# Experts' weights spread by DMA instead of by TensorE, queries moved in fewer runs, and the side engines' work reordered

## The diff under test

- The experts' weights: TensorE's 128 spreading matmuls, ScalarE's 128 copies and the `pick` matrix go. The weights of a group are turned (8 rows instead of 16), copied to `wT`, stored to DRAM, and each expert's row is loaded back into all 128 partitions by a broadcast DMA, experts 0 and 1 by SyncE's queue, 2 to 7 by ScalarE's. `wb` has two buffers. VectorE's multiplication of expert e moves from slot 4e+7 to slot 4e+9 (expert 1: slot 12), GpSimd's addition by two slots too.
- The queries: the tokens of x are laid out in another order (four quarter loads and stores instead of one), so that a DMA to `q_rows` writes two sequences' runs side by side where it wrote one; the DMAs to `q_rows` stay 16 a group.
- ScalarE makes the high half in five more slots (VectorE in five fewer); the next group's layer norm, one low half and GpSimd's inverse root move by some slots; three small VectorE operations behind the routing go.
- At the start the loads of x and the weights are shared by SyncE's and ScalarE's queues, group 1's values are projected earlier, and the last store is shared too.

```diff
+    Q_SPREAD = 16 * 4 * 2
+    QUARTERS = [(half, odd_pair, 2 * odd_pair + (half + odd_pair) % 2) for half in range(2) for odd_pair in range(2)]
+    ROWS_MOVED = 16 * len(QUARTERS)
-             (1, NORM1), (1, XN1), (0, V_OUT), (0, V_MOVE), (1, TURN_C), (1, K_OUT), (1, TURN_X), (1, Q_OUT)]
+             (0, V_OUT), (1, NORM1), (0, V_MOVE), (1, TURN_C), (1, XN1), (1, K_OUT), (1, TURN_X), (1, Q_OUT)]
-    ACT_HI = [slot for slot in range(0, U, 2) if slot != EXP]
+    ACT_HI = [slot for slot in range(U) if slot % 2 == 0 and slot != EXP or slot in (NORM1, NORM1 + 2, NORM2 + 1, NORM2 + 3, NORM2 + 5)]
-    x_v = x.rearrange("(g r b) s d -> g (b s) r d", r=PAIRS, b=2)
+    x_v = x.rearrange("(g n q) s d -> g s q n d", n=PAIRS // 2, q=4)
...
+        def spread_q(eng, half, placed):
+            for part in (2 * half, 2 * half + 1):
+                for b in range(2):
+                    row = S * PARTS * DH * b + S * DH * part
+                    to = f32(q_rows[row:row + S * DH].rearrange("p j r m -> p j (r m)"))
+                    src = f32((q_hi, q_lo)[half][:, b, :, :].rearrange("p r k -> p (r k)"))
+                    if b:
+                        eng.dma_start(to.rearrange("p j (n m) -> p j n m", n=2)[:, :, :, SEQ:3 * SEQ], src).then_inc(placed, 16)
+                    else:
+                        for at, r, n in ((0, 0, 1), (7, 1, 1), (3, 2, 2)):
+                            eng.dma_start(to[:, :, SEQ * at:SEQ * (at + n)], src[:, SEQ * r:SEQ * (r + n)]).then_inc(placed, 16)
...
         # sync, front, slot Q_OUT + 1
                     sp.wait_ge(q_hi_ready, g + 1)
-                    sp.wait_ge(q_lo_ready, g + 1)
-                    spread(sp, 0, q_rows_of, q_placed)
+                    spread_q(sp, 0, q_placed)
                     if begun(g, 2):
-                        spread(sp, 1, q_rows_of, q_placed)
+                        sp.wait_ge(q_lo_ready, g + 1)
+                        spread_q(sp, 1, q_placed)
...
         # sync
+            def spread_weight(g, odd, e):
+                if begun(g):
+                    sp.wait_ge(prod_ready, E * g + e - 1)
+                sp.dma_start(wb[:, e % 2, :], w_dram[odd, e:e + 1, :].broadcast_to([P, TOK])).then_inc(wb_loaded[e % 2], 16)
             def experts(g, odd, slot):
+                if slot == W_TURN + 2:
+                    sp.wait_ge(wT_ready, g + 1)
+                    sp.dma_start(w_dram[odd], wT[:]).then_inc(w_stored, 16)
+                    sp.wait_ge(w_stored, 16 * (g + 1))
+                    spread_weight(g, odd, 0)
+                    spread_weight(g, odd, 1)
...
         # scalar
-            def spread_weight(g, e):
-                act.wait_ge(wb_made, E * g + e + 1)
-                if e or begun(g):
-                    act.wait_ge(prod_ready, E * g + e)
-                nc.scalar.copy(wb[:], p_y[:, (e + 1) % 2, :]).then_inc(wb_ready, 1)
+            def spread_weight(g, odd, e):
+                act.wait_ge(prod_ready, E * g + e - 1)
+                act.dma_start(wb[:, e % 2, :], w_dram[odd, e:e + 1, :].broadcast_to([P, TOK])).then_inc(wb_loaded[e % 2], 16)
             def experts(g, odd, slot):
-                if slot % CH == 2:
-                    if slot > CH:
-                        spread_weight(g, slot // CH - 1)
-                    elif begun(g):
-                        spread_weight(g - 1, E - 1)
+                if slot % CH == 3 and slot // CH >= 2:
+                    spread_weight(g, odd, slot // CH)
...
         # vector
-                if slot % CH == 3:
-                    if slot > CH:
-                        weigh(g, slot // CH - 1)
+                if slot == EXP:
+                    weigh(g, 1)
+                elif slot % CH == 1 and slot != EXP + 1:
+                    if slot > 2 * CH:
+                        weigh(g, slot // CH - 2)
                     elif not first:
-                        weigh(g - 1, E - 1)
+                        weigh(g - 1, E - 2 + slot // CH)
...
         # tensor
-                if c == 0 and (e or begun(g)):
-                    pe.wait_ge(wb_ready, E * g + e)
+                if c == 0 and (e >= 2 or begun(g)):
+                    pe.wait_ge(prod_ready, E * g + e - 1)
...
-            def spread_weight(g, e):
-                if e == 0:
-                    pe.wait_ge(wT_ready, g + 1)
-                if e or begun(g):
-                    pe.wait_ge(prod_ready, E * g + e)
-                nc.tensor.matmul(p_y[:, (e + 1) % 2, :], pick[:, e, :], wT[:], start=True, stop=True).then_inc(wb_made, 1)
```

More of the change, by code:

```diff
@@ L143, in build @@
         x2_lo = sb("x2_lo", [P, 2, TOK], F32R)
-        wT = sb("wT", [P, TOK], F32R)
+        wT = sb("wT", [E, TOK])
+        w_dram = nc.dram_tensor("w_dram", [2, E, TOK], F32).ap()
         logit_max = sb("logit_max", [P, PAIRS])
@@ L165, in build @@
         h_lo = sb("h_lo", [P, NH, TOK], F32R)
-        wb = sb("wb", [P, TOK])
+        wb = sb("wb", [P, 2, TOK])
         prod = sb("prod", [P, 2, TOK])
@@ L237, in build @@
         wT_turned = sem("wT_turned")
-        round_done = sem("round_done")
         compared = sem("compared")
         wT_ready = sem("wT_ready")
-        wb_made = sem("wb_made")
-        wb_ready = sem("wb_ready")
+        w_stored = sem("w_stored")
+        wb_loaded = [sem(f"wb_loaded_{k}") for k in (0, 1)]
         up_done = sem("up_done")
@@ L322, in x_bank @@
         def x_bank(g):
-            return p_t[:] if begun(g) else p_y[:, 0, :]
+            return p_t[:] if begun(g, 2) else p_y[:, g, :]
         def o_bank(g, r):
@@ L338, in q_moves, with q_parts, of_quarter @@
         def q_moves(n):
-            return (S * n - min(n, 2)) * SPREAD
+            return (S * n - min(n, 2)) * Q_SPREAD
+        def spread_q(eng, half, placed):
[9 more added lines that the diff above has]
+                            eng.dma_start(to[:, :, SEQ * at:SEQ * (at + n)], src[:, SEQ * r:SEQ * (r + n)]).then_inc(placed, 16)
+        def q_parts(to, blocks, quarters):
+            return ((to[:, 0, 0:2, :], blocks[:, 0:8:7, :]), (to[:, 0, 2:4, :], blocks[:, 3:5, :]),
+                    (to[:, 1].rearrange("p (n r) k -> p n (r k)", r=2), quarters[:, :, SEQ:3 * SEQ]))
+        def of_quarter(rows, half, odd_pair):
+            return rows[SEQ * half:SEQ * (half + 1)].rearrange("p (n r) d -> p r n d", r=2)[:, odd_pair]
         def k_rows_of(s, b, part, rows):
             return k_rows[rows, :, s, :, :], (k_hi, k_lo)[part % 2]
-        def q_rows_of(s, b, part, rows):
-            return q_rows[rows, :, :, SEQ * b:SEQ * b + SEQ], (q_hi, q_lo)[part // 2]
         def begun(g, n=1):
@@ L354, in _ @@
         def _(sp):
[L355 to L358, removed]
+            for half, odd_pair, q in QUARTERS[0:2]:
+                sp.dma_start(of_quarter(x_in[:, 0], half, odd_pair), x_v[0][:, q]).then_inc(x_loaded, 16)
+            sp.dma_start(w_raw[:, 0, :], wk).then_inc(w_loaded, 16)
             def load_c(g):
                 if begun(g, 4):
-                    sp.wait_ge(stored, 16 * (g - 3))
+                    sp.wait_ge(stored, ROWS_MOVED * (g - 3))
                 sp.dma_start(c_in[:], c_v[g]).then_inc(c_loaded, 16)
@@ L369, in load_x @@
                     sp.wait_ge(x1_ready, PAIRS * (g - 1))
-                sp.dma_start(x_in[:, odd], x_v[g]).then_inc(x_loaded, 16)
+                for half, odd_pair, q in QUARTERS:
+                    sp.dma_start(of_quarter(x_in[:, odd], half, odd_pair), x_v[g][:, q]).then_inc(x_loaded, 16)
             def front(g, odd, slot):
@@ L419, in front @@
                     if not begun(g):
-                        sp.wait_ge(pick_ready, 1)
+                        sp.wait_ge(w_turned, 1)
                         for e, end, raw in raw_down():
@@ L429, in store @@
                 sp.wait_ge(out_ready, g + 1)
-                sp.dma_start(o_v[g], o_sb[:]).then_inc(stored, 16)
-            def experts(g, odd, slot):
+                for half, odd_pair, q in QUARTERS[0:2 if g == G - 1 else 4]:
+                    sp.dma_start(o_v[g][:, q], of_quarter(o_sb[:], half, odd_pair)).then_inc(stored, 16)
+            def spread_weight(g, odd, e):
+                if begun(g):
+                    sp.wait_ge(prod_ready, E * g + e - 1)
+                sp.dma_start(wb[:, e % 2, :], w_dram[odd, e:e + 1, :].broadcast_to([P, TOK])).then_inc(wb_loaded[e % 2], 16)
+            def experts(g, odd, slot):
+                if slot == W_TURN + 2:
[4 more added lines that the diff above has]
+                    spread_weight(g, odd, 1)
                 if slot == OUT + 1 and begun(g):
@@ L437, in drain @@
                 store(g - 1)
-                sp.wait_ge(stored, 16 * G)
+                sp.wait_ge(stored, ROWS_MOVED * G)
             by_group(sp, front, back, experts, drain)
@@ L463, in front @@
             def front(g, odd, slot):
-                if slot == NORM1:
+                if slot == (NORM1 + 1 if begun(g, 2) else NORM1):
                     inv_root(g, 0)
@@ L517, in experts @@
```

(66 more changed lines are left out.)

76 lines of the change are left out of this document (21 added, 55 removed).

## What the kernel has to compute

```python
def _L0_xattn_ref(q, k, v, Wq, Wk, Wv):          # 16 heads, head width 8
    qp = relu(einsum('bnd,od->bno', q, Wq)); kp, vp likewise
    E = NORM * einsum('bqhd,bkhd->bhqk', qh, kh)
    out = einsum('bhqk,bkhd->bqhd', softmax(E), vh)

def _L0_ffn_ref(x, router_w, up_w, down_w):      # E = 8, K = 4, H = 512
    routing_weights = softmax(einsum('bsd,de->bse', x, router_w))
    topk_weights, topk_indices = top_k(routing_weights, K)
    topk_weights = topk_weights / sum(topk_weights)
    h = gelu(einsum('bsd,edh->bseh', x, up_w))
    expert_outputs = einsum('bseh,ehd->bsed', h, down_w)
    output = sum over the K picked experts of topk_weights * expert_outputs

x = x + _L0_xattn_ref(_layernorm(x), ctx_1024, ctx_1024, Wq, Wk, Wv)
x = x + _L0_ffn_ref(_layernorm(x), router_w, up_w, down_w)
```

## Where the time went without the edit

| | before |
|---|---|
| median of 3 runs (lowest to highest) | 1149.01 us (1144.27 to 1154.07) |
| the profiled execution: its time / span | 1144.68 / 1142.9 us |
| TensorE (PE) busy | 1109.3 us, 97% |
| VectorE (DVE) busy | 958.0 us, 84% |
| ScalarE (ACT) busy | 687.9 us, 60% |
| GpSimd (POOL) busy | 691.3 us, 60% |
| DMA moved | 55.97 MB in 131200 packets |
| chain that ended last | PE 89%, DVE 5%, SP's queue 2% |

### One profiled run, no edit

How to read it: one execution, slowest core, us unless ns; L and a number is a source line. 1 busy time by engine, 2 the same in 40 slices (tenths; PEclk the granted TensorE clock), 3 DMA queues, 4 the chain that set the end, 5 groups by cost and what they waited for, 6 DMA issues and landing times.

```text
span 1142.9 us, 18909 instructions
## 1 busy us (share of the span) xinstructions
PE 1109.3 (97%) x6107; PEld 926.3 (81%) x6107; DVE 958.0 (84%) x1939; ACT 687.9 (60%) x1111; POOL 691.3 (60%) x561
## 2 busy tenths in 40 slices
PE   4889999999999999999999999999999999999998
PEld 4778788887888888788887888888788888878876
DVE  6678888988889888888988888798888988887877
ACT  2336565666656656665666656566665656666564
POOL 6244665747657484755748566584765748476673
PEclk7899999999999999999999999999999999999999
DMA  8732714436362443625235361443636243350000
GB/s 170 135 72 38 60 30 49 39 54 58 47 52 29 52 45 47 65 38 49 34 54 51 46 64 26 51 38 56 56 47 50 32 56 40 48 46 11 1 10 10
DMA packets 131200, 55.97 MB, mean 49 GB/s; under 512 B 84384, under 2 KB 129824, under 8 KB 131104
## 3 DMA queue, kind: packets, MB, share of 16 engines
q1 hardware_dynamic: 129760, 53.18, 38.7%
q0 software_dynamic: 768, 1.07, 0.9%
q10 hardware_dynamic: 576, 0.52, 0.3%
HBM read 12.78 MB, written 4.19 MB: 15 GB/s over the span
## 4 chain that ended last, share of the span: by engine, by line
PE 89%; DVE 5%; SPq 2%; issue 2%; POOL 1%; DMA 1%; ACT 1%; DVEq 0%; POOLq 0%
PE p_u L933 11%; PE p_y L933 10%; PE p_u L935 10%; PE p_u L934 10%; PE p_y L935 10%; PE p_y L934 10%; PE p_m L1064 9%; PE p_s L1043 5%; PE p_s L1025 4%; PE p_y L1115 2%; PE p_t L939 2%; SPq L336 2%; PE p_t L935 1%; PE p_t L934 1%; PE p_t L933 1%
## 5 line engine op out<-in xcount | busy, mean ns | idle before, releaser
L525 POOL TENSOR_TENSOR h_lo<-h_full,h_hi 128x512 fp32r<-128x512 f32 x256 | 342.1, 1344 | 256.5 <-DVE h_hi L894 246.9
L616 ACT ACTIVATE h_full<-p_u 128x512 f32<-128x512 f32 x512 | 306.8, 599 | 309.1 <-PE p_u L935 298.0
L897 DVE TENSOR_TENSOR h_lo<-h_full,h_hi 128x512 fp32r<-128x512 f32 x256 | 225.0, 884 | 48.0 <-ACT h_hi L621 44.5
L933 PE MATMUL p_u<-x_hi,up_hi 128*128 128x512 f32 x512 | 215.6, 421 | 1.3 <-ACT h_hi L621 1.3
L933 PE MATMUL p_y<-h_hi,dn_hi 128*128 128x512 f32 x512 | 205.4, 401 | 1.7 <-POOL h_lo L525 0.6
L935 PE MATMUL p_u<-x_hi,up_lo 128*128 128x512 f32 x512 | 202.0, 395 | 0.0
L935 PE MATMUL p_y<-h_hi,dn_lo 128*128 128x512 f32 x512 | 201.8, 394 | 0.0
L934 PE MATMUL p_u<-x_lo,up_hi 128*128 128x512 f32 x512 | 201.4, 393 | 0.0
L934 PE MATMUL p_y<-h_lo,dn_hi 128*128 128x512 f32 x512 | 201.1, 393 | 0.0
L894 DVE CAST h_hi<-h_full 128x512 fp32r<-128x512 f32 x272 | 159.8, 588 | 22.3 <-ACT h_full L616 18.8
L621 ACT ACTIVATE h_hi<-p_u 128x512 fp32r<-128x512 f32 x240 | 143.1, 596 | 0.0
(11 more groups left out here) (153 smaller groups left out, 1618.3 us busy)
## 6 DMA issues: line engine op xcount, KB each, us to landing
k_rows<-k_hi SPq DMA_DIRECT2D x124, 64.0 KB
k_rows<-k_lo SPq DMA_DIRECT2D x124, 64.0 KB
q_rows<-q_hi SPq DMA_DIRECT2D x120, 64.0 KB
q_rows<-q_lo SPq DMA_DIRECT2D x120, 64.0 KB
x_in<-in_x_dram SPq DMA_DIRECT2D x16, 256.0 KB, 9.4
c_in<-in_ctx_dram SPq DMA_DIRECT2D x16, 256.0 KB, 9.2
v_rows<-v_sb SPq DMA_DIRECT2D x64, 64.0 KB, 5.5
out_dram<-c_in SPq DMA_DIRECT2D x16, 256.0 KB, 6.9
```

Of the source, the lines that this page charges most:

```text
L525: nc.gpsimd.tensor_tensor(h_lo[:, slot % NH, :], h_full[:, slot % NH, :], f32(h_hi[:, slot % NH, :]), ALU.subtract).then_inc(h_lo_pool, 1)
L616: nc.scalar.activation(h_full[:, slot % NH, :], p_u[:, slot % 2, :], ACT.Gelu_apprx_tanh).then_inc(h_full_ready, 1)
L897: nc.vector.tensor_tensor(h_lo[:, slot % NH, :], h_full[:, slot % NH, :], f32(h_hi[:, slot % NH, :]), ALU.subtract).then_inc(h_lo_dve, 1)
L933: nc.tensor.matmul(out, lhs_hi, rhs_hi, start=start, stop=False)
```

## Expected

The prediction took TensorE to bound the kernel where the change acts: 1149 - 30 (spreading matmuls) - 5 (start) - 1 (end) = 1113 us, with a range of 1103 to 1127 us.

## Timing with the edit

| | before | after |
|---|---|---|
| median of 6 runs (lowest to highest) | 1148.97 us (1144.27 to 1157.02) | 1121.84 us (1119.73 to 1123.62) |
| the profiled execution: its time / span | 1144.68 / 1142.9 us | 1123.19 / 1121.5 us |

A forecast was written before the change was run, and what follows sets the result against it.

The forecast's parts named there:

- TensorE bounds the kernel, so a step gets shorter by what leaves TensorE, as the others have slack: In the steps: TensorE, busy 65.89 of 66.00 us, sets the length; removed work shortens it unless others make TensorE wait.
- 128 matmuls at 0.235 us are 30 us, 1.9 us a step: In the steps: one spreading matmul per expert and group leaves TensorE, counted by start-to-start distance; 30 us in all.
- VectorE and ScalarE keep their slack: In the steps: ScalarE loses eight copies, gains five high halves and six DMA issues; both keep slack at about 64 us.
- The weights' loads land in time: In the steps: eight 256 KB loads, each issued about six slots, 12 us, ahead of use, which should hide them.
- The way to be slower that was named: In every step: weight or context loads land late, TensorE waits 3 us, 1161 us in all; slower by over 1%: 0.03.
- The start gets 4 to 6 us shorter: At the start: longer runs, and high halves sent before low ones are made, take 4 to 6 us off.
- the chain over SyncE's query moves: At the start: the last chain runs over these moves, 20.4 us from 17.84 to their landing at 38.2.
- The end gains under 1 us, from one matmul less and the split store: At the end: one matmul goes and the store is split, for a gain of under 1 us.

## Review

### Why the time fell, and where the prediction was right or wrong

The change took 27.1 us off (1148.97 to 1121.84 us). The gain is in the steps behind the first, each 1.92 us shorter (67.72 to 65.80). Two things had to happen together for that: the spreading of the experts' weights leaves TensorE and ScalarE for DMA, and VectorE, ScalarE and GpSimd do their work in an order that doesn't keep TensorE waiting. With the side engines' old order and the matmuls gone a step took 67.66 us; with the new order in the old kernel it took 67.41; with both, 65.80. A third kernel takes the gain further apart: the changed one with eight matmuls of no use put in near the places of the old ones took 66.68 us a step. So, added one after the other, the order gave 0.31 us, everything else but the matmuls 0.73, and the matmuls 0.88. What makes up the 0.73 us (ScalarE's copies gone, later multiplications, another layout of the queries) wasn't separated. With the old order the matmuls are worth 0.20 and the rest nothing (67.86 us with the matmuls put in, against 67.72 in the old kernel).

- **TensorE bounds the kernel, so a step gets shorter by what leaves TensorE, as the others have slack: wrong, and this is the step that failed.** The sum of busy times (65.89 of 66.00 us) couldn't show the small waits, and slack over a whole step isn't slack at one slot. (That busy time was also read from a window of 66.00 us, which is not a whole step.) With the side engines' order put back the kernel took 1150.9 us, 29 more, though TensorE had no spreading matmul. With that order 126 matmuls more or less are worth 3.7 us; with the new one they are worth 17.0.
- **128 matmuls at 0.235 us are 30 us, 1.9 us a step: the size came out by two errors that cancel.** The spacing was right: most of the slots that lost a matmul lost 0.22 to 0.24 us. But they add up to 1.69 us a step, three other slots lost 0.91, and five grew by 0.60. That the sum comes so near is luck: with other places for the side engines' work the same matmuls were worth 0.20 us a step, and at best 0.88.
- **VectorE and ScalarE keep their slack: missed what mattered.** The prediction counted the five high halves, which are worth 6.5 us when put back alone. The moved low half of slot 18 is worth 25.3 us when put back alone and isn't in the prediction at all. There VectorE makes it, with its wait for ScalarE, ahead of the second layer norm's last statistics, and the normalised rows that TensorE needs in slot 22 come 2.5 us later; 1.1 us of these are an operation that ran beside one of GpSimd's. With all of the old order put back, which costs 29 us, TensorE waits elsewhere, for GpSimd's low halves in slots 13 and 24 (0.39 and 0.46 us a step), and slot 22 is only 0.16 us longer. So it is the order as a whole that counts, and no single wait of it.
- **The weights' loads land in time: right.** They took 3.8 us (median) from issue to landing, and TensorE's waits in the steps name no DMA. It rests on the queries' longer runs: with the old layout the kernel took 1169.0 us, 47 more, with the queries landing late and the granted clock at 0.963 instead of 0.988. The way to be slower that was named (loads late behind other traffic) was real, and the layout is what kept it away.
- **The start gets 4 to 6 us shorter: wrong in sign.** It got 5.9 us longer. The step that failed is that the chain over SyncE's query moves would set the start: those of group 0 left the chain, but a key move that landed 15.9 us after its issue took their place, and the first scores came at 41.0 us instead of 38.3. TensorE waits 2.0 us instead of 11.0 for the router's weights, but 5.9 for the normalised tokens' low half, 5.0 for the values and 5.2 for group 1's queries, of which the last landed 14.7 us after its issue. This last wait is most of the loss: the slot it stands in grew by 4.8 us. The load of x behind these queries isn't the cause (issued later: 1122.2 us), nor is the new layout alone (with the old one the first up matmul came at 77.5 us instead of 72.3). Why keys and queries land so late at the start stays open.
- **The end gains under 1 us, from one matmul less and the split store: wrong in sign.** From the last group's weights on it took 0.8 us longer: the store is two issues on each of two queues instead of one issue, 3.4 us instead of 2.7, and GpSimd's later additions keep TensorE waiting twice, 1.8 us.

The forecast of 1113 us was 9 low, which is less than the start alone accounts for (5 us off forecast, 5.9 us on measured, 11 together). Some 5.7 us of the measured gain (27.1 less 21.4) are not in the traces: the old kernel ran in half of its later runs with the lower granted clock, about 10 us longer, and the changed one didn't in its six runs. Nor did it in 24 runs with the matmuls, the old order or both put back, so neither of these is the reason by itself; what else of the change it is wasn't tried. The prediction didn't count this, so it is luck: without it the time would have come out at about the upper end of the stated range, 1127 us (an estimate: 1149 less 21.4).

In the run with only the low half of slot 18 put back, two instructions of VectorE that ran beside GpSimd were much longer than others of their kind: the low half took 1.67 us, with an addition of GpSimd begun 0.18 us earlier, and 0.69 where GpSimd had nothing under way at its start; four normalising operations took 2.23 us with GpSimd's low half beside them and 1.12 without. The Trainium skill, SBUF — State Buffer, section Who interferes with whom, says that VectorE and GpSimd share a pair of ports, and that a VectorE instruction with two SBUF inputs, as this low half is, contends with a GpSimd instruction that reads SBUF. The trace agrees: beside an addition of 1.30 us the low half lost 1.0 us. The normalising operations lost 1.1 us; they have one such input, and began 0.1 us ahead of GpSimd's low half, so that the reason is open for them.

### What to carry to other kernels

A TensorE that is busy for 99.8% of a step may still be waiting: put the lengths of equal slots, and the waits of the weight loads, of one step beside another's before all is laid at its door. When work is taken off one engine, look for the instruction on the others that stands ahead of what this engine needs next; here, with all else as in the changed kernel, the place of one low half decided over 25 us. And a load that is moved to DMA needs room there: with the old short runs on the queues the same change was 21 us slower than the old kernel (1169.0 and 1148.0 us in one comparison).

### What wasn't expected of the hardware

- Fewer short packets also took less time each: 5,145 packets of 256 bytes in a step took 51 ns each, 2,048 took 27 ns each, at about the same mean load of the DMA engines (0.42 in both steps). They are not quite the same packets, as most of those that went are the queries'.
- A store of 256 KB in four parts on two queues took longer, from first issue to the end of the span, than in one part on one queue: 3.4 and 2.7 us.
- The kernel before ran at two granted clocks on different executions, 0.975 to 0.981 and 0.986 to 0.990, with 1153.9 and 1144.3 us. The changed kernel didn't, and neither did it with the spreading matmuls or the side engines' old order put back.
